# Splitting the last group of four graphs into groups of three and one

### What does this kernel compute?

```
x = x + L0_gnn(layernorm(x), adj)     # convolutions, distance graph, GRU
x = x + L0_ffn(layernorm(x))          # 8 experts, top 2
x = x + L1_gnn(layernorm(x), adj)     # graph attention
x = x + L1_ffn(layernorm(x))          # 6 experts of three layers
x = x + L2_gnn(layernorm(x), adj)     # dense attention over the graph
x = x + L2_ffn(layernorm(x))          # product keys, below
x = x + L3_gnn(layernorm(x), adj)
x = x + L3_ffn(layernorm(x))          # 8 experts, top 2

def L2_ffn(x):                        # per token 8 heads x 16 rows of a table
    kv_scores, indices = product_keys(x)      # top 16 of 128 x 128 keys for each head
    k = sum(kv_scores * keys_table[indices])
    v = sum(kv_scores * values_table[indices])
    return causal_attention(q, k, v) @ Wo
```

### Which lines change?

Fifteen groups of four are followed by one group of three and one of one, so there are 17 groups and 19 passes in place of 16 and 18.

```diff
-SIZES = [GRAPHS] * (B // GRAPHS)
+SIZES = [GRAPHS] * 15 + [3, 1]
```

### Where does the old version spend its time?

One profiled execution on the slowest core, in us unless ns is written; L12 is line 12 of the kernel. 1 busy time (PEld: TensorE's weight loads), 2 busy tenths in 40 slices (PEclk: granted clock), 3 DMA queues, 4 the chain that ended last, 5 costly groups with the idle time before them and its releaser, 6 DMA issues. The chain is left out here.

```text
span 10730.7 us, 94126 instructions
## 1 busy us (share of the span) xinstructions
PE 4997.0 (47%) x21440; PEld 3388.8 (32%) x21440; DVE 7673.0 (72%) x28299; ACT 2330.2 (22%) x4364; POOL 7804.0 (73%) x8205
## 2 busy tenths in 40 slices
PE   6434445364544535445364444535445364443306
PEld 3222233242333323333242332323333242332204
DVE  3877687777778777686776777777787776777644
ACT  2211222122222212222122221212212122221102
POOL 0677777777777777777777777777777777777774
PEclk7656666576766767666576666767667676666657
DMA  1233333333333333333333333333333333333332
GB/s 51 83 106 105 105 108 105 105 107 105 108 105 105 108 105 108 105 106 107 105 108 105 108 105 105 107 105 108 105 105 107 105 108 105 108 105 105 106 105 65
DMA packets 419702, 1105.18 MB, mean 103 GB/s; under 512 B 131897, under 2 KB 156609, under 8 KB 418754
## 3 DMA queue, kind: packets, MB, share of 16 engines
q0 software_dynamic: 393216, 1074.27, 34.8%
q1 hardware_dynamic: 25922, 24.91, 0.7%
HBM read 1094.46 MB, written 4.19 MB: 102 GB/s over the span
## 5 line engine op out<-in xcount | busy, mean ns | idle before, releaser
L1188 POOL DMA_INDIRECT ring<-in_table_dram,idx_cur x8192 | 7802.0, 952 | 2815.8 <-issue 1958.7
L1204 DVE SCALAR_TENSOR_TENSOR ps<-ring,wgt_cur,ps 128x256 f32<-128x256 f32 x7168 | 3236.3, 485 | 1970.7 <-DMA ring<-in_table_dram,idx_cur 1918.2
L305 PE MATMUL ps<-wbig,tmps 128*128 128x128 f32 (+1 forms) x8832 | 1267.2, 325 | 1030.8 <-ACT tmps L1086 805.0
L305 PEld LDWEIGHTS ps<-wbig,tmps 128*128 128x128 f32 (+1 forms) x8832 | 1206.5, 236 | 1630.9 <-ACT tmps L1086 985.9
L305 PE MATMUL ps<-xq,wbig 128*128 128x128 f32 (+1 forms) x1280 | 474.6, 544 | 1003.6 <-DVE place L1118 609.2
L471 PE MATMUL ps<-ident,xn 128*128 128x128 f32 x512 | 141.4, 431 | 1326.0 <-DVE xn L452 1326.0
L305 PE MATMUL ps<-xnT,wbig 128*128 128x512 f32 (+2 forms) x992 | 683.3, 787 | 44.8 <-ACT xnT L465 32.4
L646 ACT ACTIVATE tmps<-ps,cols 128x512 f32<-128x512 f32 x608 | 418.0, 688 | 1134.7 <-PE ps L305 1134.7
L305 PEld LDWEIGHTS ps<-xq,wbig 128*128 128x128 f32 x1280 | 276.9, 316 | 1051.2 <-DVE place L1118 613.6
L471 PEld LDWEIGHTS ps<-ident,xn 128*128 128x128 f32 x512 | 90.7, 215 | 1357.1 <-DVE xn L452 1352.8
L657 DVE SCALAR_TENSOR_TENSOR x<-ps,sml,x 128x128 f32<-128x128 f32 x1408 | 395.2, 343 | 131.6 <-PE ps L305 118.7
(11 more groups left out here) (241 smaller groups left out, 8866.1 us busy)
## 6 DMA issues: line engine op xcount, KB each, us to landing
ring<-in_table_dram,idx_cur POOLq DMA_INDIRECT x8192, 2.8
wbig<-in_wbig_dram SPq DMA_DIRECT2D x1, 10027.0 KB, 29.7
x<-in_x_dram SPq DMA_DIRECT2D x16, 256.0 KB, 3.3
adj_row<-in_adj_dram SPq DMA_DIRECT2D x16, 256.0 KB, 3.9
out_dram<-x SPq DMA_DIRECT2D x16, 256.0 KB, 2.8
wbig<-in_wbig_dram SPq DMA_DIRECT2D x1, 1793.5 KB
cols<-in_cols_dram SPq DMA_DIRECT2D x1, 202.5 KB
rows<-in_rows_dram SPq DMA_DIRECT2D x1, 2.6 KB
```

What stands on the lines that cost most here:

```text
L305: return nc.tensor.matmul(out, lhsT, rhs, start=start, stop=stop, skip_group_check=True)
L1188: pool.indirect_dma_start(ring[:, n % RING, :], None, table_d, bass.IndirectOffsetOnAxis(lookup_slot(idx_cur, t)[:, c:c + 1], 0))\
L1204: nc.vector.scalar_tensor_tensor(acc, ring[:, n % RING, :], w, acc, ALU.mult, ALU.add)\
```

### What were the times without the change?

| | |
|---|---|
| median of 3 runs | 10711.94 us (10711.51 to 10718.14) |
| profiled execution, its own time | 10732.44 us |
| profiled execution, span | 10730.7 us |
| GpSimd (POOL) busy | 7804.0 us, 73% |
| VectorE (DVE) busy | 7673.0 us, 72% |
| TensorE (PE) busy | 4997.0 us, 47% |
| ScalarE (ACT) busy | 2330.2 us, 22% |
| mean granted TensorE clock | 0.667 of full speed |

### Did it help?

Run time stayed within half a per cent, down by 0.14%.

| | before | after |
|---|---|---|
| median of 20 runs each | 10711.58 us | 10697.12 us |
| lowest to highest | 10705.63 to 10719.32 | 10692.93 to 10702.95 |
| ratio, 95% interval | | 0.9986 (0.998 to 0.9993) |
| profiled execution, own time | 10732.44 us | 10695.16 us |
| profiled execution, span | 10730.7 us | 10693.4 us |

The change makes the kernel 14.5 us (0.14%) faster, by the interval between 7 and 21 us. The two profiled executions stand 37.3 us apart. That is more than the medians do: the profiled execution before took 20.9 us more than the median before, and 13 us more than the slowest of the 20 timed runs. So the stretches are compared one by one, and not the spans.

The account below looks back on a forecast made before the run. The prediction took GpSimd's gather queue to bound the kernel. From 10712 us it took off 46 for the shorter tail and added 48 for GpSimd running dry, about 10714, and forecast 10716 us, range 10696 to 10742.

Parts of the forecast that it names:

- What bounds the kernel: GpSimd's 8192 gathers, from 321.5 to 10619.6 us, one per 1.257 us, were said never to run dry.
- The hole and its place: Third-to-last pass, three tiles gathered under unchanged fill counts: GpSimd runs dry for about 45 to 50 us before tile 63's indices.
- 16 us of route: Route before tile 63's lookup, taken without sums as 16 us, against 20.9 us in the kernel before with sums.
- 38 us from there to the indices: Lookup of tile 63 with four experts interleaved ahead of the indices, taken without sums as 38 us.
- 10 us that the gathers still due would cover: The last 11 gathers before the hole were to cover about 10 us of route and lookup.
- The tail: Attention, l3gnn, route and experts of the last group, after the gathers: to shrink by about 46 us.
- attention 17: Attention of the last group, in the tail: 16.95 us before, to stay with one graph instead of four.
- l3gnn: Tail stage of the last group: estimated to fall from 11.3 to 8 us with one graph.
- route 11: Route of the last group, in the tail: estimated to fall from 15.9 to 11 us with one graph.
- experts 22: Experts of the last group, in the tail: 59.9 to about 22 us, a quarter of the columns but 32 short hand-overs.
- The sum: 10712 - 46 + 48, about 10714 us; forecast as 10716, no change, with chance 0.68 of within 0.2%.
- The strongest way to the other side: TensorE's clock stays low through the experts before tile 63's indices; hole 75 us, time 10741; chance of slower 0.22.

### Why the prediction missed a small gain

**The main cause.** Splitting the last group of four graphs into three and one makes the kernel 14.5 us faster, because the work behind the last gather falls from 111.1 to 56.8 us (54.3 us gained), while a new hole of 44.1 us, in which GpSimd waits for the indices of the last graph, opens in the gathers some 200 us before the end. GpSimd issues gathers back to back from 321 us to the last one, so a hole there is paid nearly in full. With the hole closed, by fewer sums per fill and one attention moved later in that pass, the kernel took 10655.97 us, 56 us less than before; with groups of two and two, whose hole is 77.2 us, it took 10751.07 us, 39 us more.

**What bounds the kernel: right.** The prediction took the gather queue as the path, without slack. The changed kernel and four variants moved the time as their holes and tails did, within 1 to 5 us. The Trainium skill ("Perfetto Trace Analysis", Optimizing DMA Performance) tells of kernels that are bound on the sequencer that issues their DMAs, seen by a track that is solid with DMA slices. Here the trace agrees but for short gaps: issues of 0.95 us stand 0.30 us apart, and besides the start and the hole no wait of GpSimd between gathers is longer than 0.3 us.

**The hole and its place: right; its size: by terms that cancel.** The prediction put the hole between the last gather of graph 62 and the indices of graph 63, from fixed fill counts that meet three graphs in place of four. Its terms were 16 us of route and 38 us from there to the indices, less 10 us that the gathers still due would cover. Measured are 20.2 (10442.06 - 10421.86), 34.9 (10476.96 - 10442.06) and 11.5 us (10433.38 - 10421.86). Both sets add up to 44 us, which is the measured hole, but that agreement is partly luck. The route is longer because the 11 sums still due fall into it; with groups of two and two, where none does, it took 16.5 us. The four experts ahead of the indices do belong to the hole: with the lookup put first it fell to 29.9 us.

**The tail: the failed step.** The prediction let the tail, the work behind the last gather, shrink by 46 us, and it shrank by 54.3. By parts, predicted against measured: attention 17 and 16.4 us, l3gnn (the graph half of the last layer) 8 and 4.9, route 11 and 8.6, experts 22 and 21.4; the last step and the store, a term that the prediction left out, took 1.5 us less as well. The large term, the experts, was right to 1 us. For l3gnn and route the prediction gave 8 and 11 us without a working. How their time divides between columns and hand-overs the runs don't settle, since the clock moved too: l3gnn took 11.3 us with four graphs at a granted clock of 1.00, 9.0 with two at 0.73, and 4.9 with one at 0.93.

**The sum: a second failed step.** The prediction's own terms for the hole give 44 us (16 + 38 - 10), but it widened them to 45 to 50 without a reason and added 48, and then rounded 10714 up to 10716. Its terms as they stand would have given 10710 us, and with the measured tail 10702. The measured terms leave a gain of 10 us; with 46 for 54.3 and 48 for 44.1 it became a loss of 2, forecast as no change with a chance of 0.68. So the main mechanism was right and the direction wrong. The measured 10697.12 us lies just inside the low end of the range; 4 of the 19 us between it and 10716 are what the account of holes and tail leaves open.

**The strongest way to the other side did not come.** The prediction named as its main way to a slower kernel a TensorE clock that stays low through the experts ahead of the indices. The windows of the kernel after show the granted clock at 0.52, nearly the lower level of 1.2 GHz, while the route ended and the lookup began, and at 1.00 (2.4 GHz) once the experts ran back to back. Columns are us, then busy time and instructions of PE, PEld, DVE, ACT and POOL, then the clock, DMA share and GB/s:

```profile
10433.00:10449.00 16.00, 8.96 (x29) 5.88 (x30) 13.91 (x93) 4.38 (x7) 0.37 (x1) 0.52 0.04 14
10449.00:10478.00 29.00, 29.00 (x165) 20.87 (x165) 20.37 (x62) 10.99 (x16) 0.49 (x1) 1.00 0.00 1
```

### What carries over to other kernels?

In a software pipeline over a saturated queue, a smaller last group shortens the drain, but it also gives the pass before it less queue work to cover the same fixed order of instructions. Read the two apart, as holes in the queue and time behind its last entry, and adjust the interleaving in that pass together with the group sizes: here that turned 14.5 us into 56. When the forecast is a difference of two terms of 50 us, an error of a few us in each decides its sign. So add the terms as they were worked out, without rounding them all to the same side, and give each small stage a range of its own.

### What did the runs show of the hardware?

- The experts' time is proportional to the columns down to two graphs, and not below. From one expert's addition to the next it is 7.0 us with four graphs, 5.26 with three, 3.51 with two (1.75 us a graph), but 2.34 us with one, each at a granted clock of 1.00. What sets that floor is open. By the records TensorE is busy for 16.48 of 17.00 us (10674 to 10691) with one graph, so waits between the engines are at most a small part of it.
- A gather's issue differs a little between executions of the same instructions. The profiled execution before has a median issue of 949 ns, every later profile 946. Without its hole the kernel after issued one per 1.254 us, against 1.257 before; over 8191 intervals that makes 26 of the 37 us between the two profiled spans. The medians stand only 14.5 us apart and do not show it. What sets it is open.
- The gathers land 2.8 us (median) after their issue, before and after. The Trainium skill ("DMA: Bandwidth & Descriptors", Anatomy of one DMA) gives a fixed 2.0 us and a part that grows with the bytes; as an estimate by that page a gather of 131,072 bytes takes 2.3 us, so the page is near. At the end this delay shows: the last sum starts 2.7 us after the last issue (10639.31 - 10636.6).
